# Issuing the recurrence's first lag product behind twenty instead of eight of the second chunk's maxima

### What does this kernel compute?

```python
scores = jnp.einsum('bhid,bhjd->bhij', q, k) * scale
attn = jax.nn.softmax(scores + causal_mask, axis=-1)
y_softmax = jnp.einsum('bhij,bhjd->bhid', attn, v)
...
def step(state, inp):
    q_t, k_t, v_t = inp
    hebbian = v_t[..., :, None] * k_t[..., None, :]
    state = retention * state + Gamma * hebbian
    y_t = jnp.einsum('bhij,bhj->bhi', W_static + state, q_t)
    return (state, y_t)
...
y = alpha * y_softmax + (1.0 - alpha) * y_stp
...
x = x + _L0_attn_ref(_layernorm(x, axis=-1), ...)
x = x + _L0_ffn_ref(_layernorm(x, axis=-1), L0_ffn_weight, L0_ffn_bias)
```

### Which lines change?

The lag product and its copy, which stood behind the maximum numbered 8 of the second chunk, stand behind the one numbered 20 (`MAXES[1]` is 80). The shift of the first chunk stays behind number 8. On GpSimd, SyncE and VectorE the order of work is the same as before; on TensorE the lag matmul moves behind twelve more maxima, and on ScalarE, which has no part in the maxima, the order is the same too.

```diff
@@ -177,6 +177,7 @@
             steps.append(("max", 0, s, n))
         if release and n == 8:
             steps.append(release)
+        if s > 0 and n == MAXES[s] // 4:
             steps += [("lag", 0, 0, 2), ("lag_evac", 0, 0, 2)]
         if n == MAXES[s] - 1:
             steps += [("fold", 0, s), ("shift_turn", 0, s, s)]
```

### Where does the old version spend its time?

One profiled execution on the slowest core, in us unless ns is written; L12 is line 12 of the kernel. 1 busy time (PEld: TensorE's weight loads), 2 busy tenths in 40 slices (PEclk: granted clock), 3 DMA queues, 4 the chain that ended last, 5 costly groups with the idle time before them and its releaser, 6 DMA issues. The chain is left out here.

```text
span 1808.7 us, 44565 instructions
## 1 busy us (share of the span) xinstructions
PE 1648.9 (91%) x17460; PEld 596.2 (33%) x17464; DVE 1520.7 (84%) x1717; ACT 1390.4 (77%) x2835; POOL 1188.7 (66%) x1138
## 2 busy tenths in 40 slices
PE   4898589999999999999999999999999999997844
PEld 2553113332333333323333333233333232332722
DVE  3556889999989999999899999988999999821777
ACT  2453158889888888898888888988888889997333
POOL 1100568777877787777777777877788888860720
PEclk9898569999999999999999999999999999999875
DMA  2685442314222422241224222322243221201702
GB/s 84 216 258 170 115 96 62 91 58 106 59 69 84 111 64 84 66 98 59 69 84 112 65 83 69 95 59 69 84 113 81 82 88 34 77 8 40 243 21 82
DMA packets 115345, 163.19 MB, mean 90 GB/s; under 512 B 30081, under 2 KB 57793, under 8 KB 115137
## 3 DMA queue, kind: packets, MB, share of 16 engines
q1 hardware_dynamic: 112608, 158.74, 30.5%
q10 hardware_dynamic: 2528, 1.64, 0.3%
HBM read 121.87 MB, written 38.01 MB: 88 GB/s over the span
## 5 line engine op out<-in xcount | busy, mean ns | idle before, releaser
L1429 DVE TENSOR_REDUCE pmax<-PS 128x2 f32<-128x1024 f32 (+2 forms) x1120 | 1205.4, 1130 | 87.2 <-PE PS L1228 66.0
L1382 ACT ACTIVATE probs<-PS 128x512 f32<-128x512 f32 (+3 forms) x2304 | 1150.1, 576 | 158.0 <-PE PS L1266 79.4
L1293 PE MATMUL PS<-probs,V_g 128*17 128x256 f32 (+3 forms) x5064 | 395.8, 385 | 4.1 <-ACT o_t L1403 3.7
L1136 POOL TENSOR_TENSOR v_exp<-v_exp,k_rows 128x512 f32<-128x512 f32 x256 | 322.0, 1286 | 30.7 <-DMA v_exp<-qkv_t 30.6
L1266 PE MATMUL PS<-Q_st,K_st 50*128 50x512 f16 (+3 forms) x1408 | 289.0, 364 | 8.0 <-ACT probs L1382 6.5
L1178 POOL TENSOR_TENSOR state<-odd,q_rows 128x514 f32<-128x514 f32 x256 | 281.9, 1133 | 6.1
L1228 PE MATMUL PS<-K_st,Q_st 48*128 48x512 f16 (+3 forms) x1408 | 273.1, 357 | 0.2
L1293 PE MATMUL PS<-probs,V_first 128*17 128x256 f32 (+2 forms) x3296 | 265.3, 394 | 2.2 <-ACT o_t L1403 2.2
L1266 PE MATMUL PS<-Q_st,K_first 50*128 50x512 f16 (+3 forms) x896 | 194.5, 380 | 11.6 <-ACT probs L1382 5.7
L1228 PE MATMUL PS<-K_first,Q_st 48*128 48x512 f16 (+1 forms) x832 | 179.2, 392 | 18.5 <-DVE pmax L1429 18.3
L1167 POOL COPY carry<-odd 128x4 f32<-128x4 f32 x64 | 12.0, 188 | 252.8 <-DVE odd L1464 252.8
(11 more groups left out here) (170 smaller groups left out, 1471.8 us busy)
## 6 DMA issues: line engine op xcount, KB each, us to landing
v_exp<-qkv_t SPq DMA_DIRECT2D x256, 256.0 KB
qkv_t<-proj SPq DMA_DIRECT2D x24, 512.0 KB, 3.8
qk_parts<-parts SPq DMA_DIRECT2D x16, 512.0 KB, 5.3
Q_st<-qk_parts SPq DMA_DIRECT2D x192, 32.0 KB, 3.7
v_rows<-vaug SPq DMA_DIRECT2D x8, 544.0 KB, 6.1
xin<-x SPq DMA_DIRECT2D x8, 512.0 KB, 6.3
k_rows<-qkv_t SPq DMA_DIRECT2D x16, 256.0 KB, 4.2
q_rows<-qkv_t SPq DMA_DIRECT2D x16, 256.0 KB, 6.2
```

Source lines behind the costliest of these rows:

```text
L1136: pool.tensor_tensor(v_exp[:, n % RING], v_exp[:, n % RING], k_rows[:, b % 2], ALU.mult)\
L1293: mm = pe.matmul(PS[h * VW:h * VW + VN, out_bank(g, s), first:end], v[:, kt, h * VN:(h + 1) * VN], probs[:, tile % P_SLOTS, h, first - r * ...
L1382: act.activation(probs[:, tile % P_SLOTS, h, 0:CH - r * P], PS[:, step[5], 0:CH - r * P], ACT.Exp, scale=SCORE_SCALE).then_inc(exp_done, 1)
L1429: dve.tensor_reduce(pmax[:, s % 2, pair * TPC + j:GH * TPC:PAIRS * TPC, blk], PS[:, bank:bank + SIDES, 0:width], AX.X, ALU.max).then_inc(m ...
```

### How long did it take before?

| | |
|---|---|
| time, median of 3 runs | 1810.58 us (1809.74 to 1814.14) |
| the profiled execution's own time | 1810.45 us |
| its span in the trace | 1808.7 us |
| busy: TensorE matmul (PE) | 1648.9 us, 91% |
| busy: VectorE (DVE) | 1520.7 us, 84% |
| busy: ScalarE (ACT) | 1390.4 us, 77% |
| busy: GpSimd (POOL) | 1188.7 us, 66% |
| mean granted TensorE clock | 0.947 |

### What happened to the run time?

New time over old: 0.998, so close to no change.

The kernel took 1807.67 us (median of 15 runs, 1804.95 to 1812.87), against 1811.11 us before (15 runs, 1807.38 to 1814.16): a ratio of 0.998, 95% interval 0.9971 to 0.9988, or 2.2 to 5.3 us less. The profiled execution of the kernel after has a span of 1811.1 us and is, at 1812.87 us, the longest of its fifteen; where it lies behind that of before is in parts that the change does not touch, as the table under the experiments shows. So the two traces are compared stage by stage, not by their ends.

The account below looks back on a forecast made before the run. The prediction took VectorE to bound the start of the attention stage, with TensorE full from the first scores on. Losing a 2.68 us stall and gaining one of 1.3 us gives 1.4 us, hence 1809.2 us, range 1806.5 to 1812.5 us.

Parts of the forecast that it names:

- The stall of 2.68 us goes: Start of the attention stage: VectorE's 2.68 us idle around the lag product vanishes, as no wait for GpSimd's kq is left.
- A new stall of about 1.3 us appears: At the lag product's new place, behind a narrow pair, its 1.22 us of TensorE stall VectorE about 1.3 us, an estimate.
- Net 1.4 us up to the first score tiles: Last maxima, shift and first scores end earlier by 2.68 - 1.3 = 1.4 us.
- ScalarE's copy of the lag result about 3 us later, GpSimd perhaps 1 us, at no cost: Behind the lag product: copy and four scalings some 3 us later, GpSimd perhaps 1 us; its 26.51 us scan wait absorbs it.
- TensorE is full from the first score tiles on, and the gain stays as it is: From the first scores on TensorE is full (57.16 of 60 us, then 98.07 of 100), so the 1.4 us should stay.
- The way to the other side, a rise to full clock some 12 us later: Behind 240 us: shifted work delays full clock some 12 us, half lost, about 1816 us; slower by over 0.3% had 0.04.

Follow-up runs that it names:

- the three comparisons of the whole kernel: The changed kernel, lag product behind maximum 20 instead of 8, measured three times against the kernel before: ratios 0.998, 0.9986 and 0.999.
- all eight traces: Three of the kernel before, three of the changed one, one with kq ahead of the memset (0.9977), one with the lag product behind maximum 25 (0.9986).
- the first comparison: The changed kernel's first measurement against the kernel before: 1807.67 against 1811.11 us, ratio 0.998 (0.9971 to 0.9988).
- four kernels: The kernel before, the changed one (0.998), before with kq ahead of the memset (0.9977), and changed with the lag product behind maximum 25 (0.9986).

### Why the forecast had the right sign and too small a size

The forecast was 1809.2 us, 1.4 us less than before; measured were 1807.67 against 1811.11 us, 2.2 to 5.3 us less. That lies in the stated range and within the 0.3% that was given the most weight, but the size of the gain was missed.

**What was changed in time, in short.** The main cause of the gain is that VectorE no longer stalls while the lag product waits for kq, GpSimd's product of the keys and queries: its stall at the lag product was 2.68 us before and is 1.79 us in the new place, where no wait for kq is left. From GpSimd's first memset of the attention stage (189.73 us before, 190.70 us after) to the first score tile that feeds an exponential (239.44 and 239.18 us) the kernel took 49.71, 49.71 and 49.70 us before the change and 48.48, 48.50 and 48.49 us after it: 1.2 us, the same in every trace. Making kq ahead of the memset, with the lag product where it was, took away the same wait, cut the stall to 0.54 us and shortened that stage by 2.14 us; the whole kernel took 0.9977 of the time before (0.9967 to 0.9988). That shows the wait for kq to be the cause, not the product's 1.22 us as such.

**The stall of 2.68 us goes.** Right. The reductions ran on through the place where it stood.

**A new stall of about 1.3 us appears.** Right in kind, too small: 1.79 us. The product was put inside a pair whose predecessor is 256 columns wide (0.40 us of matmuls, a short reduction). VectorE had run dry at 203.07 us, just as the product began (203.06 us). The product's 1.22 us would have been near the forecast; but the second half of the pair had to follow it, and VectorE's reduction began only 0.58 us behind the product's end, at 204.86 us. Set between two pairs of full width, behind maximum 25, the product left VectorE a stall of 0.16 us, and the first score tiles came 1.38 us earlier still.

**Net 1.4 us up to the first score tiles.** Measured 1.2 us. Idle time in front of the 40 reductions fell by 1.0 us (4.4 to 3.4); the other 0.2 us are not pinned to a row.

**ScalarE's copy of the lag result about 3 us later, GpSimd perhaps 1 us, at no cost.** Right in the part that matters. Counted from the start of the stage, the copy came 4.5 us later (198.90 - 189.73 = 9.17 us, 204.32 - 190.70 = 13.62 us) and GpSimd's weighting 0.4 us later; GpSimd still had 24.79 us to wait for the scan.

**TensorE is full from the first score tiles on, and the gain stays as it is; the clock was named only as a way to lose time.** This is the step that missed. The gain did not stay at its size, it grew: from the first score tiles to the end of the recurrence the kernel took 1369.04, 1369.26 and 1368.23 us before and 1367.98, 1367.89 and 1368.02 us after. The means differ by 0.9 us. With the 1.2 us this makes 2.1 us, against 2.2 to 5.3, 0.5 to 4.3 and -0.5 to 4.0 us less in the three comparisons of the whole kernel; the last two alone would leave room for 1.4 us. The reason for the 0.9 us is, for the most part, the granted clock 16.0 us (before) and 17.9 us (after) behind the first score tiles. There TensorE falls from 2.4 to 1.2 GHz: before as a wait of 1.57 us for ScalarE's exponentials ends, after 1.9 us behind the end of such a wait of 2.20 us. Clock (PEclk) in the first trace before:

```profile
255.50:262.00 6.50, 5.95 (x39) 1.19 (x39) 4.82 (x5) 4.13 (x9) 6.34 (x7) 0.50 1.03 168
262.00:262.50 0.50, 0.50 (x8) 0.13 (x4) 0.43 (x1) 0.23 (x1) 0.50 (x1) 0.71 0.68 104
263.00:300.00 37.00, 36.29 (x430) 11.72 (x422) 35.12 (x34) 32.02 (x68) 31.85 (x30) 1.00 0.27 80
```

and after:

```profile
257.00:257.50 0.50, 0.50 (x10) 0.13 (x4) 0.50 (x2) 0.01 (x1) 0.50 (x2) 0.62 0.93 168
257.50:260.50 3.00, 3.00 (x24) 0.84 (x26) 1.81 (x3) 1.71 (x4) 2.92 (x4) 0.50 0.99 162
261.00:300.00 39.00, 38.29 (x446) 12.31 (x443) 37.27 (x36) 33.99 (x71) 33.51 (x32) 1.00 0.23 72
```

It stayed at the lower level for 6.8 us before and 3.4 us after. GpSimd's second carry copy, ahead of this stretch, comes 19.4 us behind the first score tile in all eight traces, within 0.03 us; the third, behind it, comes 39.80 to 40.15 us behind that tile in the three traces with 6.8 us and 38.96 to 39.00 us in the five with 3.4 us. By the means that is 0.94 us of difference, and the last copy shows 1.06 us, so most of it arises between the second and the third. The Trainium skill, "TensorE: Matmul & The Clock Gate", section "What's actually happening", says that the activity monitor runs freely and does not restart with the kernel, so that the point of transition depends on where the work falls in it. The traces agree in so far as the kernel before showed both lengths, 6.8 us twice and 3.4 us once; that this is the reason is not shown.

**The way to the other side, a rise to full clock some 12 us later.** It did not come: behind the first score tile the clock rose 9.2 us before and 7.7 us after. Its price was also added up too high: 1809.2 us and half of 12 us make about 1815 us, not 1816.

**Why this earlier rise gives nothing.** With it TensorE got ahead. But both traces then wait for the recurrence's chain. Before:

```profile
253.09 5.87 POOL L1136 TENSOR_TENSOR v_exp<-v_exp,k_rows 128x512 f32<-128x512 f32 x4
253.17 2.28 DVE L1464 TENSOR_TENSOR_SCAN odd<-decay_x,sums 128x516 f32<-128x516 f32 x1 [2.10 <-POOL sums L1157]
...
254.39 0.53 ACT L1391 ACTIVATE pairs<-v_exp,decay 128x256 f32<-128x256 f32 x1 [1.67 <-POOL v_exp L1136]
...
255.46 0.61 PE L1266 MATMUL PS<-Q_st,K_first 50*128 50x512 f16 x1 [1.57 <-ACT probs L1382]
```

and after:

```profile
252.83 5.87 POOL L1137 TENSOR_TENSOR v_exp<-v_exp,k_rows 128x512 f32<-128x512 f32 x4
...
252.90 2.27 DVE L1465 TENSOR_TENSOR_SCAN odd<-decay_x,sums 128x516 f32<-128x516 f32 x1 [2.73 <-POOL sums L1158]
254.12 0.52 ACT L1392 ACTIVATE pairs<-v_exp,decay 128x256 f32<-128x256 f32 x1 [2.30 <-POOL v_exp L1137]
...
255.18 0.39 PE L1267 MATMUL PS<-Q_st,K_first 50*128 50x512 f16 x1 [2.20 <-ACT probs L1383]
```

ScalarE stands in its scaling of the recurrence's operand until GpSimd's first product is there, its exponentials stand behind that, and TensorE behind them. TensorE's idle time is 2.20 us where it was 1.57, and TensorE goes on 16.00 us behind its first score tile after the change and 16.02 us before it; in all eight traces this is between 15.98 and 16.02 us. What the clock gave up to here was lost in this wait; only the second, shorter half-clock stretch counted.

**What stays open.** Whether the change makes the short stretch likelier, or three traces of it fell short by chance. Making kq first had it short as well; setting the product behind maximum 25, with a smaller stall than either, had it long (6.8 us), took 1368.97 us from the first score tiles to the last carry copy, and in total 0.9986 of the time before (0.9978 to 0.9995), as the changed kernel did beside it (0.9986, 0.9976 to 0.9997). The surplus of the first comparison's middle (3.4 us) over the 2.1 us of the traces is not assigned either: the stages that the change does not touch differ by up to 4 us between executions of one kernel.

### What carries over to other kernels?

Before an engine that takes its steps in order is given one that needs another engine's result, look when that result is there: here one small matmul stood in front of 36 of the forty reductions on the critical engine, behind a memset that had nothing to do with it, and either moving it or making its operand ahead of the memset removed the wait. Place such a step between whole pairs of buffers and away from narrow ones: the same 1.22 us cost VectorE 1.79 us inside a pair behind a narrow one and 0.16 us between two full ones (which of the two counts for more was not tried). A gain of about 1 us ahead of a stretch at half clock is to be forecast with an allowance of about 1 us in either direction, as the longer and the shorter length of that stretch differed by 1.06 us here, and one unchanged kernel showed both.

### What did the runs show of the hardware that was not expected?

The first scan that VectorE begins behind the score tiles took 2.28 us before and 2.27 us after, against a median of 1.22 us over the 64 scans, and the four GpSimd products beside it 5.87 us instead of 4.97 us elsewhere in the trace. The scan reads two tensors in SBUF, and GpSimd's products do too. The Trainium skill, "SBUF — State Buffer", section "SBUF: two separate sides", says that a VectorE instruction with two SBUF inputs and a GpSimd instruction that reads SBUF take a shared pair of ports in turn, whole instructions at a time. The rows agree: the scan begins 0.08 us (before) or 0.07 us (after) behind the first product and takes 1.06 us longer than usual, nearly one product's median of 1.28 us. Where a scan began first in the trace before, at 433.44, 792.18 and 1151.01 us, it kept its 1.22 to 1.23 us, and the product that began during it took 1.71 to 2.18 us; where one began 0.18 us behind a product, at 1511.83 us, it took 2.22 us. That the overlap is the cause was read from the traces and not tried by a run.

The half-clock stretch behind the score tiles came in two lengths, 6.8 and 3.4 us, and nothing between, in eight traces of four kernels.
